# Sending a chunk's normalised rows up to four chunks ahead of the recurrence

## The chip, the cores and the metric

The kernel runs on one core of a Trainium2 chip. The metric is the device time of one execution in microseconds (us). Five engines run their own instruction lists beside each other and meet at semaphores: PE (TensorE, matmuls; PEld is its weight load), DVE (VectorE), ACT (ScalarE), POOL (GpSimd) and SP (which only issues DMAs here).

## The reference, cut to what matters

The input x has 8 sequences of 1024 tokens with 128 features. Every token is normalised, and the normalised token feeds two branches whose results are added to x.

```python
xn = layernorm(x)
x = x + mamba2(xn, ...) + moe(xn, ...)

# mamba2: project xn, causal convolution of 4 taps, silu, then per sequence a
# recurrence over chunks: y = (masked C B^T) Xdt + C state; state = decay * state + B^T (Xdt * decay_to_end)
# gate with silu(z), rms norm, project back to 128 features
# moe: softmax router over 8 experts, the best 2 per token, silu(x Wg) * (x Wu) Wd, weighted sum
```

## The kernel before, in words

**Stages.** The program first computes token statistics, the router and the decays for all 64 chunks (a chunk is 128 tokens; a sequence has SC = 8 chunks and NB = 8 sequences). Then comes the recurrence, 64 chunks one after another (`over_sequences`: sequence 0 written out, sequences 1 to 6 as a loop, sequence 7 written out). Then the experts work on 72 blocks of 256 slots, and at the end the two expert results of each token are summed and stored.

**The link between the branches.** The experts read tokens sorted by expert, from the DRAM tensor `slots_d`. The recurrence stage fills it on the side: for chunk j, ACT writes the normalised rows of the chunk into one of R = 4 buffers (`row`, line 556, signals `xn_done`), POOL adds the token number and weight and the second copy (`prepare_rows`, lines 403, 405, 409), and POOL scatters 128 rows to the slot of each token's first expert and 128 to that of its second (`scatter`, line 414, an indirect DMA that counts on `scat[r]`). A buffer is written again only when its last scatters have landed.

**One chunk of the recurrence.** PE's order in `sequence` is: exponents of the next chunk, `front` of the next chunk (B, C and x transposed; in the last chunk of a group of four it stands at the end, behind `silu`), one tile of the next group's projection (`project`), `project_out` of chunk j-3, `middle` (line 745: the chunk's own part, the part from the state, and the state's increment), `turn_y`, and another projection tile. `middle(j)` waits for `y_done` of chunk j-1 (DVE, line 1096) and for `xde_done` of its own chunk (POOL, line 394). DVE's order is `outputs` of j-1 (lines 1091, 1094, 1096), `skip` and `gate` of j-2, `by_token` of j+1 (`xdt` at line 1075), and the convolution's taps in between (line 999). ACT keeps projected tiles, exponentiates decays, writes the rows, and once in four chunks runs `silu` (line 523) behind a table load. In the last four chunks of the last sequence there is no projection and no tap; there ACT and DVE split the experts' weights into two parts instead (`weights_high`, line 607, and `weights_low`, line 1168).

**POOL in one chunk.** It is one list in order: `state_k` (line 424, the state times its decay, for the next `outputs`), `prepare_rows`, first scatter, `inputs_to_end` for the next chunk (`xde`, line 394), second scatter. So `xde` of chunk j+1 stands behind the rows of chunk j.

**Behind the recurrence.** SP loads slot blocks (line 323) when the last gate is done and all scatters have landed; PE starts the experts with `turn_x` (line 831) and `gate_up` (line 824) when ACT has kept the last output (`o_kept`, line 564).

Of the kernel before, what the change touches and what calls it, by code (L numbers as in the profile page):

```python
# [40 lines left out]
SC = SEQ // P  # L41
# [10 lines left out]
ROW = D + 4  # L52
R = 4
TURN0, TURN1 = 2, MP // R
EPS = 1e-5
EXP_FLOOR = -104.0
MASKED = -1.0e30
# [2 lines left out]
def program(nc, x, ln_w, ln_b, w_in_t, w_dt, conv_w, conv_b, dt_bias, a_log, d_skip, rms_w, w_out_t,  # L60
            router, gate_w, up_w, down_w, out):
    ctx = ExitStack()
    with ctx:  # L63
# [145 lines left out]
        def by_head(t):  # L209
            return t.rearrange("p (h c) -> p h c", h=NH)  # L210

        def tile_ix(nn):
            return bass.ds(nn, 1)

        def per_head(t, nn):

            return t[:, tile_ix(nn), :].rearrange("p a h -> p (a h)").unsqueeze(2).broadcast_to([P, NH, HD])
# [10 lines left out]
        def over_pairs(eng, stages, beside=()):  # L228


            def turn(m, checked):
                for r in range(R):
                    for fn, lag in stages:
                        if not checked or 0 <= m * R + r - lag < MP:
                            fn(m + (r - lag) // R, (r - lag) % R)
                    if not checked:
                        for fn in beside:
                            fn(m - TURN0, r)
# [7 lines left out]
            for m in range(TURN1, -(-(MP + max(lags)) // R)):  # L246
                turn(m, True)

        def is_first(m):
            return isinstance(m, int) and m <= 0  # L250

        def is_last(b):
            return isinstance(b, int) and b == NB - 1
# [96 lines left out]
        def _(pool):  # L350
# [40 lines left out]
            def inputs_to_end(nn, u):  # L391

                pool.wait_ge(xdt_done, nn + 1)
                nc.gpsimd.tensor_tensor(by_head(xde[:, u, :]), by_head(xdt[:, u, :]), per_head(e_end, nn),  # L394
                                        ALU.mult).then_inc(xde_done, 1)

            def prepare_rows(b, j):

                nn, r = b * SC + j, j % R
                if not (is_first(b) and j < R):  # L400
                    pool.wait_ge(slots_done, 1)
                    pool.wait_ge(scat[r], 16 * K * (b * 2 + j // R))
                nc.gpsimd.tensor_copy(rows[:, r, :, D:D + 2],
                                      meta[:, tile_ix(nn), :, :].rearrange("p a k v -> p (a k) v")).then_inc(row_done, 1)
                nc.gpsimd.tensor_copy(slot_st[:, r, :],
                                      slot_i[:, tile_ix(nn), :].rearrange("p a k -> p (a k)")).then_inc(row_done, 1)
                pool.wait_ge(xn_done, nn + 1)
                pool.sem_inc(scatters, 1)
                nc.gpsimd.tensor_copy(rows[:, r, 1, 0:D], rows[:, r, 0, 0:D]).then_inc(row_done, 1)  # L409
                pool.wait_ge(row_done, 3 * (nn + 1))  # L410
                pool.sem_inc(scatters, 1)

            def scatter(r, c):
                nc.gpsimd.indirect_dma_start(  # L414
                    out=slots_d, out_offset=bass.IndirectOffsetOnAxis(ap=slot_st[:, r, c:c + 1], axis=0),
                    in_=rows[:, r, c, :], in_offset=None).then_inc(scat[r], 16)

            def sequence(b):
                for j in range(SC):
                    nn = b * SC + j  # L420
                    if j:

                        pool.wait_ge(state_done, nn)
                        nc.gpsimd.tensor_tensor(by_head(state_k[:, :]), by_head(state[:, :]),  # L424
                                                per_head(e_tot, nn), ALU.mult).then_inc(keep_done, 1)
                    prepare_rows(b, j)
                    scatter(j % R, 0)
                    if not (is_last(b) and j == SC - 1):
                        inputs_to_end(nn + 1, (j + 1) % 2)
                    scatter(j % R, 1)  # L430

            inputs_to_end(0, 0)
            over_sequences(pool, sequence)
# [19 lines left out]
        def _(act_e):  # L453
# [44 lines left out]
            def keep_proj(g6, i, par):  # L498

                act_e.wait_ge(proj_ps, g6 + i + 1)  # L500
                t = ORDER[i]
                A(proj[:, t, HALO:] if t < NCT else group_act(par)[:, t, :], bank[0][:, :], ACT.Identity,  # L502
                  bias=proj_b[:, t:t + 1]).then_inc(proj_done, 1)

            def tap0(g6, i, par):

                act_e.wait_ge(proj_done, g6 + i + 1)
                t = ORDER[i]
                A(group_act(par)[:, t, :], proj[:, t, HALO:], ACT.Identity, bias=cb_c[:, t:t + 1],  # L509
                  scale=taps[:, t, HALO:]).then_inc(tap0_done, 1)  # L510

            def halo(g, par):

                src = proj[:, :, GT:] if par else xw_hi[:, 0:HALO].bitcast(F32).unsqueeze(1).broadcast_to([P, NCT, HALO])
                A(proj[:, :, 0:HALO], src, ACT.Copy).then_inc(halo_done, 1)
                act_e.wait_ge(halo_done, g + 1)

            def silu(g, par):
                act_e.wait_ge(taps_done, (g + 1) * NCT * HALO)
                act_e.wait_ge(proj_done, (g + 1) * NAT)  # L520
                conv, gate = (act[:, (par * NAT + t) * GT:(par * NAT + t + n) * GT]
                              for t, n in ((0, NCT), (NCT, NAT - NCT)))
                A(conv, conv, ACT.Silu).then_inc(silu_done, 1)
                A(gate, gate, ACT.Silu).then_inc(gate_silu, 1)

            def decays(nn, u):

                act_e.wait_ge(dd_done, nn + 1)
                A(l_sb[:, u, :], bank[2][:, :], ACT.Exp).then_inc(l_done, 1)  # L529
# [20 lines left out]
            def row(nn, r, uses):  # L550

                act_e.wait_ge(norm_done, 2)
                if uses is not None:
                    act_e.wait_ge(scat[r], 16 * K * uses)
                t = tile_ix(nn)
                A(rows[:, r, 0, 0:D], x_sb[:, t, :].rearrange("p a d -> p (a d)"), ACT.Identity,
                  bias=nmr1[:, t], scale=r1[:, t]).then_inc(xn_done, 1)

            def keep_out(nn):
                act_e.wait_ge(norm_done, 2)  # L560
                act_e.wait_ge(o_done, nn + 1)
                act_e.wait_ge(xn_done, nn + 1)
                A(x_sb[:, tile_ix(nn), :].rearrange("p a d -> p (a d)"), bank[7][:, 0:D], ACT.Copy)
                A(ssq[:, tile_ix(nn)], bank[7][:, D:D + 1], ACT.Copy).then_inc(o_kept, 1)
# [5 lines left out]
            def sequence(b):  # L570
                first, last = is_first(b), is_last(b)
                for j in range(SC):
                    nn, q, g = b * SC + j, j % GC, j // GC
                    more = not (last and g == 1)
                    nxt, g6 = b * 2 + g + 1, (b * 2 + g + 1) * NAT
                    if not (first and j < 4):
                        keep_out(nn - 4)
                    if not (last and j == SC - 1):
                        decays(nn + 1, (j + 1) % 2)
                    row(nn, j % R, None if first and j < R else b * 2 + j // R)  # L580
                    if more and q == 0:
                        halo(nxt, 1 - g)
                    if more and q < 3:
                        keep_proj(g6, 2 * q, 1 - g)
                    if more and q == 0:
                        tap0(g6, 0, 1 - g)
                    if more and q == 3:
                        silu(nxt, 1 - g)
                    if not (first and j < 2):
                        square(nn - 2, j % 2)  # L590
                    if more and q == 1:

                        tap0(g6, 2, 1 - g)
                    if more and q < 3:
                        keep_proj(g6, 2 * q + 1, 1 - g)
                    if more and q < 2:
                        tap0(g6, 2 * q + 1, 1 - g)
                    if last and g == 1 and q:
                        weights_high(q - 1)
# [257 lines left out]
        def _(dve):  # L857
# [25 lines left out]
            chain(V.tensor_scalar(var, var, 1.0 / D, None, ALU.mult))  # L883
            V.tensor_scalar(t_a, var, EPS, None, ALU.add).then_inc(var_done, 1)
            dve.wait_ge(sq_r1, 1)
# [3 lines left out]
            chain(V.tensor_tensor(t_b, t_b, var, ALU.mult))  # L889
            V.tensor_scalar(q_in, t_b, EPS, None, ALU.add).then_inc(q_done, 1)  # L890
            dve.wait_ge(sq_q, 1)
# [286 lines left out]
            dve.wait_ge(o_kept, NT)  # L1178
            V.tensor_scalar(t_a, ssq, 1.0 / DI, EPS, ALU.mult, ALU.add).then_inc(ms_done, 1)
            dve.wait_ge(rms_sq, 1)  # L1180
# [86 lines left out]
```

## Time and profile before

| what | us |
|---|---|
| median of 3 runs (794.35 to 801.6) | 796.2 |
| the profiled execution | 802.98 |
| its span, first to last instruction | 801.0 |
| PE busy in the span | 645.4 (81%) |
| DVE busy | 591.8 (74%) |
| ACT busy | 467.7 (58%) |
| POOL busy | 458.0 (57%) |

Time is the outer measure; the span is what the profile shows, and the two differ by 2 us that lie around it. The first scatter starts at 123.1 us of the span and the last at 523.1 us; the experts run from 528 to about 752 us. In timeline rows the columns are start, duration, engine, line, operation, output and inputs, count, and in brackets the idle time of that engine just before, with what ended it.

### The profile page before, as it was taken

To read this page: it belongs to the slowest core of one execution; us is meant where nothing else is said; L and a number is where in the kernel's file an instruction comes from. 1 tells how busy PE (TensorE), PEld (TensorE's weight loads), DVE (VectorE), ACT (ScalarE), POOL (GpSimd) and SP (SyncE) were. 2 spreads that over 40 slices of the span, in tenths; PEclk is the share of its full clock that TensorE was granted. 3 is DMA by queue.
4 is the path that set the end of the run, shared out by engine and by line. 5 is a ranking of instruction groups with operands and counts; after the bars stand their busy time and mean duration, and the time that the engine had idled before them with its cause. 6 is when DMAs were issued, how large, how long until landed. Compare 5 with 4: busy or idle time off the path is not lost. (4 is left out here: it accounts for less than half of the span.)

```text
span 801.0 us, 15618 instructions
## 1 busy us (share of the span) xinstructions
PE 645.4 (81%) x3782; PEld 535.4 (67%) x3783; DVE 591.8 (74%) x1486; ACT 467.7 (58%) x966; POOL 458.0 (57%) x615
## 2 busy tenths in 40 slices
PE   0695618898899999898999988779999999999500
PEld 0694306776677777677777776658888888888400
DVE  7787897788987789878998888845666666666223
ACT  0452425687676776787677777535666666666300
POOL 3000006577766677777777777815666666666653
PEclk9999999899998899999999999959999999999855
DMA  9960100000000000000000001513333333334099
GB/s 302 275 146 0 29 0 19 19 27 24 26 22 21 22 21 22 24 25 19 24 22 25 22 25 46 162 34 91 105 108 113 108 105 107 115 101 117 22 289 338
DMA packets 72134, 62.51 MB, mean 78 GB/s; under 512 B 9544, under 2 KB 65231, under 8 KB 72112
## 3 DMA queue, kind: packets, MB, share of 16 engines
q1 hardware_dynamic: 63408, 45.19, 21.1%
q0 software_dynamic: 8704, 17.06, 6.2%
q8 instruction: 9, 0.15, 0.1%
q14 instruction: 13, 0.11, 0.0%
HBM read 30.73 MB, written 32.54 MB: 79 GB/s over the span
## 5 line engine op out<-in xcount | busy, mean ns | idle before, releaser
L440 POOL DMA_INDIRECT moe_d<-raw,slot_st x144 | 141.4, 982 | 92.8 <-issue 90.3
L414 POOL DMA_INDIRECT slots_d<-rows,slot_st x128 | 145.2, 1134 | 64.2 <-POOL rows L409 32.0
L999 DVE SCALAR_TENSOR_TENSOR act<-raw,taps,act 128x512 f32<-128x512 f32 x192 | 157.7, 828 | 9.7 <-ACT act L509 8.2
L394 POOL TENSOR_TENSOR xde<-xdt,e_end 128x256 f32<-128x256 f32 x64 | 45.6, 712 | 134.7 <-DVE xdt L1075 133.2
L745 PE MATMUL bank<-xdt,m_sb 128*128 128x64 f32 x512 | 75.1, 293 | 35.4 <-DVE y_sb L1096 25.9
L623 ACT ACTIVATE l_sb<-bank 128x256 f32<-128x256 f32 x144 | 47.4, 381 | 81.1 <-PE bank L824 81.1
L745 PEld LDWEIGHTS bank<-xdt,m_sb 128*128 128x128 f32 x512 | 66.8, 204 | 39.9 <-DVE y_sb L1096 29.0
L1189 DVE CAST x_hi<-bank 128x256 fp32r<-128x256 f32 x72 | 30.6, 425 | 76.1 <-PE bank L831 70.5
L850 PE MATMUL bank<-act,raw 128*128 x576 | 76.2, 276 | 0.2 <-issue 0.2
L850 PEld LDWEIGHTS bank<-act,raw 128*128 128x128 f32 x576 | 70.0, 192 | 0.5 <-issue 0.5
L824 PE MATMUL bank<-xw_hi,x_hi 128*128 x144 | 64.2, 446 | 4.0 <-DVE x_lo L1191 4.0
L502 ACT ACTIVATE raw<-bank,proj_b 128x512 f32<-128x512 f32 x64 | 44.0, 688 | 33.1 <-PE bank L712 32.5
L1203 DVE SCALAR_TENSOR_TENSOR m_sb<-l_sb,rows,bank 128x256 f32<-128x256 f32 x144 | 62.4, 475 | 1.3 <-ACT l_sb L623 1.3
L1075 DVE TENSOR_TENSOR xdt<-bank,dts 128x256 f32<-128x256 f32 x64 | 26.7, 417 | 48.5 <-PE bank L733 48.5
L568 ACT ACTIVATE sq<-yg 128x256 f32<-128x256 f32 x64 | 26.3, 410 | 57.2 <-DVE yg L1126 57.0
L824 PE MATMUL bank<-xw_lo,x_hi 128*128 x144 | 57.9, 402 | 0.0
L824 PE MATMUL bank<-xw_hi,x_lo 128*128 x144 | 57.7, 401 | 0.0
L509 ACT ACTIVATE act<-raw,cols,taps 128x512 f32<-128x512 f32 x64 | 52.0, 812 | 1.7
L712 PE MATMUL bank<-xw_hi,w_hi 128*128 (+1 forms) x96 | 48.4, 504 | 5.5 <-ACT raw L502 3.2
L529 ACT ACTIVATE l_sb<-bank 128x512 f32<-128x512 f32 x64 | 38.3, 598 | 21.7 <-PE bank L723 21.5
L764 PEld LDWEIGHTS bank<-wo_sb,yg 128*128 128x128 f32 x256 | 35.9, 197 | 20.9 <-issue 19.0
L424 POOL TENSOR_TENSOR state_k<-state,e_tot 128x256 f32<-128x256 f32 x56 | 37.4, 668 | 20.8 <-DVE state L1094 11.4
(231 smaller groups left out, 1717.9 us busy)
## 6 DMA issues: line engine op xcount, KB each, us to landing
slots_d<-rows SPq DMA_DIRECT2D x8, 1188.0 KB, 13.4
rows<-slots_d SPq DMA_DIRECT2D x72, 132.0 KB
act<-moe_d SPq DMA_DIRECT2D x12, 512.0 KB, 7.3
x_sb<-in_x SPq DMA_DIRECT2D x8, 512.0 KB, 6.5
act<-in_x SPq DMA_DIRECT2D x64, 64.0 KB, 2.0
out<-x_sb SPq DMA_DIRECT2D x8, 512.0 KB, 7.2
moe_d<-raw,slot_st POOLq DMA_INDIRECT x144
slots_d<-rows,slot_st POOLq DMA_INDIRECT x128, 2.6
```

What stands on the lines that cost most here:

```text
L394: nc.gpsimd.tensor_tensor(by_head(xde[:, u, :]), by_head(xdt[:, u, :]), per_head(e_end, nn), ALU.mult).then_inc(xde_done, 1)
L414: nc.gpsimd.indirect_dma_start(out=slots_d, out_offset=bass.IndirectOffsetOnAxis(ap=slot_st[:, r, c:c + 1], axis=0), in_=rows[:, r, c, :], ...
L440: nc.gpsimd.indirect_dma_start(out=moe_d, out_offset=bass.IndirectOffsetOnAxis(ap=slot_st[:, r, c:c + 1], axis=0), in_=ym[r][:, c * D:(c + ...
L502: A(proj[:, t, HALO:] if t < NCT else group_act(par)[:, t, :], bank[0][:, :], ACT.Identity, bias=proj_b[:, t:t + 1]).then_inc(proj_done, 1)
L509: A(group_act(par)[:, t, :], proj[:, t, HALO:], ACT.Identity, bias=cb_c[:, t:t + 1], scale=taps[:, t, HALO:]).then_inc(tap0_done, 1)
L623: a = A(l_sb[:, r % 2, c * F:(c + 1) * F], bank[2 + 2 * (r % 2) + c][:, 0:F], ACT.Silu)
L712: m = mm(bank[0][:, :], w[:, c], v[:, bass.ds(b * SW + PADW + half * GT, GT)], start=(a == 0), stop=(a == 2))
L745: mm(bank[5][:, h * HD:(h + 1) * HD], m_sb[:, u, h * P:(h + 1) * P], xdt[:, u, h * HD:(h + 1) * HD], start=True, stop=True)
L824: gu = mm(bank[2 + 2 * (r % 2) + c][:, :], xs[:, r % 2, c * P:(c + 1) * P], w[:, bass.ds(ex * (2 * F), 2 * F)], start=(a == 0), stop=(a == 2))
L850: o = mm(bank[1 + 6 * (r % 2)][:, c * D:(c + 1) * D], ht[r % 2][:, (2 * c + f) * P:(2 * c + f + 1) * P], dn_sb[:, bass.ds(ex * (2 * D) + f ...
L999: V.scalar_tensor_tensor(out=group_act(par)[:, t, :], in0=proj[:, t, k:k + GT], scalar=taps[:, t, k:k + 1], in1=group_act(par)[:, t, :], o ...
L1203: h = V.scalar_tensor_tensor(out=m_sb[:, r % 2, c * F:(c + 1) * F], in0=l_sb[:, r % 2, c * F:(c + 1) * F], scalar=rows[:, r, c, D + 1:D + ...
```

## The change

A function `sent_at(b, j)` says which chunks' rows are sent in turn j of sequence b. In sequence 0 the turns send the chunks 0; 1, 2; 3; 4, 5; 6; 7, 8; 9; 10, 11 (turns 1, 3, 5 and 7 send two, and the last of these belong to sequence 1). In sequences 1 to 6 and in turns 0 to 3 of sequence 7 turn j sends the chunk four ahead. Turns 4 to 7 of sequence 7 send none. ACT's `row` calls move with it. In a turn with two chunks, `xde` of the next chunk stands between the two scatters of the second one.

```diff
+LEAD = SC // 2
...
+        def sent_at(b, j):
+
+            if is_first(b):
+                return [(0, c) for c in range(j + j // 2, j + (j + 1) // 2 + 1)]
+            if is_last(b) and j >= LEAD:
+                return []
+            return [(b, j + LEAD)]
...
                         pool.wait_ge(state_done, nn)
                         nc.gpsimd.tensor_tensor(by_head(state_k[:, :]), by_head(state[:, :]),
                                                 per_head(e_tot, nn), ALU.mult).then_inc(keep_done, 1)
-                    prepare_rows(b, j)
-                    scatter(j % R, 0)
-                    if not (is_last(b) and j == SC - 1):
+                    sent = sent_at(b, j)
+                    for b_, c in sent:
+                        prepare_rows(b_, c)
+                        scatter(c % R, 0)
+                        if c == sent[-1][1] and not (is_last(b) and j == SC - 1):
+                            inputs_to_end(nn + 1, (j + 1) % 2)
+                        scatter(c % R, 1)
+                    if not sent and j < SC - 1:
                         inputs_to_end(nn + 1, (j + 1) % 2)
-                    scatter(j % R, 1)
...
-                    row(nn, j % R, None if first and j < R else b * 2 + j // R)
+                    for b_, c in sent_at(b, j):
+                        row(b_ * SC + c, c % R, None if first and c < R else b_ * 2 + c // R)
```

## Rows read from the trace of the kernel before

**Rows 1.** Busy time by stage: sequence 0, sequences 1 to 6, last four chunks

```profile
core 0: us, PE busy (x) PEld busy (x) DVE busy (x) ACT busy (x) POOL busy (x), PEclk, DMA share, GB/s
119.70:173.40 53.70, 45.95 (x242) 36.03 (x242) 43.14 (x96) 34.60 (x61) 35.60 (x54) 0.94 0.06 20
173.40:478.10 304.70, 278.02 (x1604) 220.03 (x1604) 258.78 (x573) 223.15 (x422) 223.01 (x331) 0.94 0.07 23
...
503.20:523.10 19.90, 15.89 (x104) 14.05 (x104) 16.54 (x39) 9.32 (x24) 15.63 (x28) 0.93 0.39 115
```

**Rows 2.** Waits of POOL from 126.6 to 175.3 us: total, times, longest

```profile
POOL state_k L424 <- DVE state L1094: 3.4, 3, 2.2
POOL xde L394 <- DVE xdt L1075: 3.1, 2, 2.8
POOL state_k L424 <- DVE state L1098: 2.3, 1, 2.3
```

**Rows 3.** Timeline of POOL, turn 1 of sequence 0

```profile
128.83 0.60 POOL L424 TENSOR_TENSOR state_k<-state,e_tot 128x256 f32<-128x256 f32 x1 [2.26 <-DVE state L1098]
129.39 0.64 POOL L403 COPY rows<-meta 128x4 f32<-128x4 f32 x1
...
131.74 1.02 POOL L414 DMA_INDIRECT slots_d<-rows,slot_st  x1 [0.82 <-POOL rows L409]
132.79 0.62 POOL L394 TENSOR_TENSOR xde<-xdt,e_end 128x256 f32<-128x256 f32 x1
133.58 1.28 POOL L414 DMA_INDIRECT slots_d<-rows,slot_st  x1 [0.17 <-issue]
```

**Rows 4.** Timeline of POOL, turns 4 and 7 of the last sequence

```profile
503.24 0.62 POOL L424 TENSOR_TENSOR state_k<-state,e_tot 128x256 f32<-128x256 f32 x1
503.80 0.40 POOL L403 COPY rows<-meta 128x4 f32<-128x4 f32 x1
...
505.36 1.02 POOL L414 DMA_INDIRECT slots_d<-rows,slot_st  x1 [0.82 <-POOL rows L409]
...
507.20 1.01 POOL L414 DMA_INDIRECT slots_d<-rows,slot_st  x1 [0.17 <-issue]
...
521.75 1.03 POOL L414 DMA_INDIRECT slots_d<-rows,slot_st  x1 [0.82 <-POOL rows L409]
523.09 0.97 POOL L414 DMA_INDIRECT slots_d<-rows,slot_st  x1 [0.30 <-issue]
```

**Rows 5.** Timeline of sequence 0, DVE and PE

```profile
133.90 0.41 DVE L1091 TENSOR_TENSOR yo_sb<-bank,e_cs 128x256 f32<-128x256 f32 x1
...
135.02 1.10 PE L745 MATMUL bank<-xdt,m_sb 128*128 128x64 f32 x8 [0.98 <-DVE y_sb L1096]
...
146.67 0.42 DVE L1075 TENSOR_TENSOR xdt<-bank,dts 128x256 f32<-128x256 f32 x1 [4.25 <-PE bank L733]
```

**Rows 6.** Timeline of the end of the last sequence, PE and DVE

```profile
513.05 1.07 PE L745 MATMUL bank<-xdt,m_sb 128*128 128x64 f32 x8 [1.37 <-POOL xde L394]
...
515.08 0.42 DVE L1091 TENSOR_TENSOR yo_sb<-bank,e_cs 128x256 f32<-128x256 f32 x1
...
515.95 0.41 DVE L1096 TENSOR_TENSOR y_sb<-yo_sb,bank 128x256 f32<-128x256 f32 x1
...
518.69 1.08 PE L745 MATMUL bank<-xdt,m_sb 128*128 128x64 f32 x8 [2.64 <-POOL xde L394]
...
518.76 1.23 DVE L1168 TENSOR_TENSOR xw_lo<-raw,xw_hi 128x1024 fp32r<-128x1024 f32 x1 [1.43 <-ACT xw_hi L607]
...
521.02 0.42 DVE L1091 TENSOR_TENSOR yo_sb<-bank,e_cs 128x256 f32<-128x256 f32 x1 [1.03 <-PE bank L749]
...
528.43 0.69 PE L831 MATMUL bank<-ident,rows 128*128 128x128 f32 x2 [0.48 <-ACT tok L564]
```

**Rows 7.** Busy time and granted clock in one microsecond of the end

```profile
520.00:521.00 1.00, 1.00 (x6) 0.70 (x5) 0.00 (x0) 0.00 (x0) 0.94 (x4) 0.63 0.20 68
```

**Rows 8.** Chain that ended last: the first and a later gate_up

```profile
531.81 2.92 PE bank L824 x6
...
543.88 1.40 PE bank L824 x6
```

## The prediction

> **What bounds the kernel now.** I read the stages first, then POOL's waits, then the timeline at the two places where the change alters POOL's list: sequence 0, which gets four more chunks of rows, and the last four chunks, which lose theirs. In the stages [rows 1] POOL is busy 35.6 of 53.7 us in sequence 0. That looks like a third to spare, but busy time leaves out the gaps inside a turn: the 0.82 us between the copies and the first scatter [rows 3] are no wait for another engine. What POOL really has to spare are its waits for DVE: 3.4 + 3.1 + 2.3 = 8.8 us between 126.6 and 175.3 us [rows 2]. These are turns 1 to 7 of sequence 0, so POOL is occupied for 48.7 - 8.8 = 39.9 us in seven turns, 5.7 us a turn, where sequences 1 to 6 take 304.7 / 48 = 6.35 us a chunk [rows 1]. POOL is not the bound there, but it has little room. In the middle of the recurrence DVE comes last: `middle` of chunk 2 starts at 135.02 us on `y_sb` [rows 5], while its other input, `xde`, was done at 132.79 + 0.62 = 133.41 us [rows 3], 1.6 us ahead.
>
> At the end it is the other way round. `middle` of the chunks 6 and 7 waits for POOL's `xde`, 1.37 and 2.64 us [rows 6], because without projection and taps the chunk is shorter than POOL's turn: from 503.24 us to the end of the second scatter, 508.21, POOL works without a wait, 4.97 us [rows 4]. Here POOL bounds the chain, by 4.0 us together.
>
> **The change: turns of the loop.** In sequences 1 to 6 and turns 0 to 3 of sequence 7 the same instructions stand in the same order, only for a later chunk. The buffer that is written again was last scattered four turns earlier, as before. I cost this at nothing, on both sides; no wait is added that was not there.
>
> **The change: sequence 0, what is added.** Turns 1, 3, 5 and 7 get one more set each: three small copies, the gap, two scatters. From the first copy to the first scatter is 2.35 us beside the taps [rows 3] and 1.56 us without them [rows 4]; two scatters with nothing between start 1.34 us apart [rows 4]; the second takes 1.01 to 1.28 us [rows 3, 4]. A set is 1.56 + 1.34 + 1.01 = 3.9 us clean and 2.35 + 1.34 + 1.28 = 5.0 us beside taps. I take 4.2: once POOL is late, PE and then DVE wait, and taps become rarer beside it; that is nearer to the clean row.
>
> Four sets are 16.8 us, and POOL's list of turns 1 to 7 becomes 39.9 + 16.8 = 56.7 us where it had 48.7. If it fills every wait, it ends 8.0 us later; the first wait of 2.3 us lies ahead of turn 1's first set and can't be filled, so the other end is 10.3. The wait of 2.8 us for `xdt` at the boundary of the group (DVE itself stood 4.25 us there [rows 5]) can be filled, since turn 3 then still has its second set to do. I take the lower part, 8.5 us, for the lateness of POOL's list.
>
> Not all of it is lateness of the recurrence. What waits for POOL is `middle`, for `xde`; `state_k` stands ahead of the rows, but is needed only by the next `outputs`. `xde` was 1.6 us early, so the first 1.6 us are free. The next 1.3 us are given back in sequence 1: its turn 0 has no `state_k` (0.6 us [rows 3]), and one turn of 5.7 us against 6.35 us gains 0.65. So 8.5 - 1.6 - 1.3 = 5.6 us stay. They reach the end of the chain thus: `xde` late, `middle` late on PE, behind it in PE's order the second projection tile, behind that on ACT the kept tile and, in turns 3 and 7, `silu`, then `front`, then DVE's `xdt`. Below this the cost may fall to 0, if the single turns between the double ones absorb it (two periods are 12.7 us; a single and a double turn are 5.7 + 5.7 + 4.2 = 15.6 us, so that would need 2.9 us per pair to be hidden); above it is 10.3.
>
> The other added work is small. ACT gets four more `row` calls; it is busy 34.6 of 53.7 us [rows 1], and only the calls ahead of `silu` in turns 3 and 7 lie on the path, inside the 5.6. The eight scatters' data are nothing on DMA engines that are 6% busy [rows 1].
>
> **The change: the last four chunks, what is removed.** POOL's turn shrinks to `state_k` and `xde`, and both waits of `middle`, 4.0 us, go. What is late next? `middle` 6 comes 1.4 us earlier. `outputs` of chunk 6 start at 515.08 us with DVE never idle before it [rows 6], so that point moves only by what POOL's reads cost DVE; I give it 0.4 us. `y_sb` of chunk 6 ends at 516.36, and `middle` 7 can follow at about 516.2 instead of 518.69. Then the weights come: DVE's `weights_low` at 518.76 waits for ACT's `weights_high`, not for POOL, and ends at 519.99 [rows 6]; with the earlier `gate` it may move by half a microsecond. `outputs` of chunk 7, 521.02 before, then start at about 519.4: 1.6 us earlier. The rest, to the first expert block at 528.43, which waits for ACT's last kept output and not for scatters [rows 6], follows in the same steps. So 1.6 us of the 4.0; the ends are 0.5 (the weights' chain doesn't move and paces DVE) and 4.0 (both waits whole). The slot loads on SP come earlier too, but nothing waits for them there.
>
> **The sum.** +5.6 - 1.6 = +4.0 us. The profiled execution took 802.98 us, 801.0 of it in the span, and would take 807.0. It was itself 6.8 us above the median of 796.2, a spread as large as the effect, so I put the difference on the median: 800.2 us, half a per cent slower. Runs of this kernel lie within 1% of each other, 8 us, and that is about what can be told from no change.
>
> **A rule against the change.** The same three copies take 0.8 us longer beside the taps, 2.35 against 1.56 us [rows 3, 4]. The tap instruction at line 999 reads two operands from SBUF. The Trainium skill, "SBUF — State Buffer", section "Who interferes with whom", says that a DVE instruction with two SBUF inputs contends with a GpSimd instruction that reads SBUF, the later one waiting. This trace agrees. By that rule the change takes sets from a stage without taps, where they are cheap, to one with taps, where each would cost 5.0 us; the sum would be that of the second rival below.
>
> **Rivals.**
> The first is that the added sets are hidden: POOL's waits of 8.8 us and the 1.6 us lead of `xde` take them up, and DVE, which never loses a tap, sets the pace as before. Cost 0 to 1 us, gain 1.6: 795.4 us. For it speaks that `middle` could be late by some microseconds while DVE still had taps to do (PE waited for `y_sb` 0.98 us even at 135.02 [rows 5]); against it, that a single and a double turn exceed two chunks by 2.9 us, and that PE's second projection tile, which feeds the taps and `silu`, stands behind `middle`.
>
> The second is on the slower side: POOL becomes the bound of the whole of sequence 0, with every set beside taps. It decides from the point where a pair of turns exceeds two chunks even after the group boundary. 39.9 + 4 x 5.0 = 59.9, that is 11.2 over 48.7, with the unfilled 2.3 us 13.5; less 1.6 and 1.3 it is 10.6, and with the end's 1.6 the kernel is 9.0 us slower: 805.2 us. For it speak the contended copies; against it, that a late POOL thins out the taps.
>
> The third is that the change doesn't do what it says at the end: the scatters go, but the weights' chain paces the last chunks, and only 0.5 us come back or less. With 5.6 in sequence 0 that is 801.3 us.
>
> The fourth is the clock. In the last chunks it fell to the lower of its two levels, 0.63 granted on average in the microsecond from 520 [rows 7], after PE had stood 2.64 us, and the first `gate_up` took 2.92 instead of 1.40 us [rows 6, 8]. If PE, with shorter waits, kept the high level into the experts, two such groups save 3.0 us and the last outputs perhaps 2: 5 us more, 795.2 us. Against it speaks that PE stands again behind the last output, where ACT loads a table. In sequence 0 the opposite can happen: longer waits of PE ahead of `middle`, and a fall; I leave that inside the range.
>
> **How the numbers follow.** Forecast 0.40 (797 to 803), hidden 0.22, dear sets 0.18, no gain at the end 0.12, clock kept 0.08. The likeliest gives 800.2. The low end of the range, 793.5, takes in the hidden case and the kept clock with the measurement's own scatter; the high end, 807, takes in the dear sets. What is left out (full 4.0 us back and nothing paid; a POOL bound and a fallen clock together) is below 2 in 10. Faster by over 1% is below 788.2: only the clock and the hidden case together reach there, 0.03. Slower by over 1% is above 804.2: most of the second rival and the tail of the forecast, 0.16. Within 1%: 0.81.
>
> **What would show it.** In the trace of the changed kernel the last scatter starts near 503 us plus the lateness, not at 523. In sequence 0 `middle` of the chunks 2, 4, 6 and 8 or their neighbours waits for POOL's `xde`, up to 3 us or more each time, and sequence 0 is 5 to 6 us longer than 53.7 us. POOL has no wait for `state` in turns 2, 4 and 6. Sequences 1 to 6 keep 6.35 us a chunk. From `state_k` in turn 4 of the last sequence to the first `turn_x` of the experts, 528.43 - 503.24 = 25.2 us before [rows 4, 6], about 1.6 us are gone, and no `middle` there waits for `xde`. The prediction is wrong if sequence 0 keeps its length, if the loop's chunks change theirs, or if the end loses more than 4 us, which only the clock could bring.

## The result, and the profile after

The changed kernel takes 807.4 us (median of 15 runs, 802.98 to 810.01); 15 runs of the kernel before have a median of 801.6 (794.35 to 807.61). The ratio is 1.0079, 95% interval 1.0053 to 1.0105: 0.8% slower, 4 to 8 us. The prediction had the sign and the order, slower by 4.0 us, but its time of 800.2 us and the end of its range, 807.0, are too low. The profiled executions lie closer together than the medians, 804.55 us against 802.98; what that hides is told below.

Busy time by stage in the changed kernel, columns as in [rows 1]: sequence 0, sequences 1 to 6, and the stretch from `middle` of chunk 60 to `middle` of chunk 63.

```profile
119.70:182.10 62.40, 51.14 (x254) 40.00 (x254) 44.95 (x101) 37.74 (x67) 43.56 (x75) 0.89 0.08 26
182.10:483.10 301.00, 273.56 (x1602) 215.86 (x1601) 256.85 (x573) 223.40 (x424) 220.67 (x333) 0.96 0.07 23
508.70:521.20 12.50, 11.59 (x83) 10.02 (x82) 11.75 (x30) 5.01 (x13) 4.02 (x7) 1.00 0.45 133
```

From the first `xde` (119.79 us) to the ninth (182.09), sequence 0 is 62.3 us long where it was 53.7 [rows 1]. In the last chunks POOL is nearly idle: 4.0 of 12.5 us.

The timeline of POOL, turn 1 of sequence 0 in the changed kernel, answers to [rows 3].

```profile
128.90 0.60 POOL L433 TENSOR_TENSOR state_k<-state,e_tot 128x256 f32<-128x256 f32 x1 [2.25 <-ACT rows L569]
129.46 0.65 POOL L412 COPY rows<-meta 128x4 f32<-128x4 f32 x1
...
131.81 1.02 POOL L423 DMA_INDIRECT slots_d<-rows,slot_st  x1 [0.82 <-POOL rows L418]
133.14 1.13 POOL L423 DMA_INDIRECT slots_d<-rows,slot_st  x1 [0.30 <-issue]
134.27 0.19 POOL L412 COPY rows<-meta 128x4 f32<-128x4 f32 x1
...
135.62 1.17 POOL L423 DMA_INDIRECT slots_d<-rows,slot_st  x1 [0.82 <-POOL rows L418]
136.81 0.62 POOL L403 TENSOR_TENSOR xde<-xdt,e_end 128x256 f32<-128x256 f32 x1
...
182.88 1.11 POOL L423 DMA_INDIRECT slots_d<-rows,slot_st  x1 [0.17 <-ACT rows L569]
```

`xde` of chunk 2 starts at 136.81 instead of 132.79 us, 4.0 us later. The second set's copies take 1.35 us to the scatter, the first set's 2.35, as before. The last row shown ends turn 7 at 183.99 us. In the kernel before turn 7 ended at 175.20:

```profile
174.19 1.01 POOL L414 DMA_INDIRECT slots_d<-rows,slot_st  x1 [0.16 <-issue]
```

PE's `middle` rows show what follows; first the kernel before, chunks 8, 9, 10, 59 and 60 (these rows were not shown yet), then the changed kernel, chunks 2, 6, 8, 9, 10, 59, 60 and 63, and the first block of the experts.

```profile
175.51 1.08 PE L745 MATMUL bank<-xdt,m_sb 128*128 128x64 f32 x8
182.01 1.11 PE L745 MATMUL bank<-xdt,m_sb 128*128 128x64 f32 x8 [1.06 <-DVE y_sb L1099]
188.38 1.11 PE L745 MATMUL bank<-xdt,m_sb 128*128 128x64 f32 x8 [0.46 <-DVE y_sb L1096]
...
498.09 1.10 PE L745 MATMUL bank<-xdt,m_sb 128*128 128x64 f32 x8 [1.04 <-DVE y_sb L1096]
503.18 1.10 PE L745 MATMUL bank<-xdt,m_sb 128*128 128x64 f32 x8 [0.22 <-DVE y_sb L1096]
```

```profile
137.58 1.08 PE L759 MATMUL bank<-xdt,m_sb 128*128 128x64 f32 x8 [3.47 <-POOL xde L403]
...
169.03 1.58 PE L759 MATMUL bank<-xdt,m_sb 128*128 128x64 f32 x8 [2.06 <-POOL xde L403]
...
182.86 1.08 PE L759 MATMUL bank<-xdt,m_sb 128*128 128x64 f32 x8 [0.20 <-POOL xde L403]
189.25 1.10 PE L759 MATMUL bank<-xdt,m_sb 128*128 128x64 f32 x8 [0.95 <-DVE y_sb L1113]
195.62 1.10 PE L759 MATMUL bank<-xdt,m_sb 128*128 128x64 f32 x8 [0.47 <-DVE y_sb L1110]
...
501.04 1.97 PE L759 MATMUL bank<-xdt,m_sb 128*128 128x64 f32 x8 [1.04 <-DVE y_sb L1110]
508.72 1.08 PE L759 MATMUL bank<-xdt,m_sb 128*128 128x64 f32 x8
...
521.15 1.10 PE L759 MATMUL bank<-xdt,m_sb 128*128 128x64 f32 x8 [0.92 <-DVE y_sb L1110]
...
531.42 0.69 PE L845 MATMUL bank<-ident,rows 128*128 128x128 f32 x2 [0.48 <-ACT tok L577]
```

Sequence 0 costs 182.86 - 175.51 = 7.35 us at chunk 8, and 7.24 at the chunks 9 and 10: in this execution next to nothing is given back in sequence 1. Two of the runs below have the same sequence 0 and were profiled too (the lead spent in turns 0 to 3, and the changed kernel again). There chunk 8 starts at 182.51 and 182.54 us, chunk 10 at 194.87 and 194.91: 7.0 us late, of which 0.5 comes back. From chunk 60 to the first block of the experts it is 531.42 - 508.72 = 22.7 us, where it was 528.43 - 503.18 = 25.25: 2.5 us gained, and no `middle` there waits for `xde`.

Between these two, the rows differ by something the change did not make. From chunk 10 to chunk 59 the changed kernel takes 305.4 us, the kernel before 309.7; then chunk 59 starts with 1.97 us for its eight matmuls instead of 1.10 and needs 7.68 us instead of 5.09 to the next. That is PE at the lower of its two levels (0.59 granted on average from 501 to 508.7 us), after the same wait of 1.04 us behind which it stayed at the higher level in the kernel before. Such falls come in some executions at one place and in some at another. All runs list their mean granted clock, and it explains most of the spread: in the 110 runs of the kernel before and the 154 of the others, one common least-squares slope gives 0.45 us less per 0.001 of clock, with 1.2 us of scatter left. (One run of the sets in turns 1 and 5, 809.05 us, belongs to a second, slower state and is left out.) I therefore give, beside each ratio, the difference to the kernel before at equal mean clock, from that line, with its 95% half-width. For the changed kernel it is +5.0 +- 0.6 us. Its mean clock is 0.9346, and 0.9367 in the kernel before, so by that line about 1 us of the loss goes with the lower clock. The line is a fit over whole runs and no experiment with the clock, and a difference at equal clock leaves out what a change itself does to the clock; the ratio holds both.

### The profile page after: what moved, and what is told of

It reads as the page before. It is cut to its first block and busy times, and to the rows that moved or that the text cites. A ratio compares the mean times of both kernels' runs of the same rounds, so it can differ in the third digit from the quotient of the medians.

```text
span 802.8 us, 15618 instructions
## 1 busy us (share of the span) xinstructions
PE 644.7 (80%) x3782; PEld 533.4 (66%) x3783; DVE 589.5 (73%) x1486; ACT 467.8 (58%) x966; POOL 449.8 (56%) x615
## 5 line engine op out<-in xcount | busy, mean ns | idle before, releaser
L403 POOL TENSOR_TENSOR xde<-xdt,e_end 128x256 f32<-128x256 f32 x64 | 43.3, 676 | 135.6 <-DVE xdt L1089 134.2
L433 POOL TENSOR_TENSOR state_k<-state,e_tot 128x256 f32<-128x256 f32 x56 | 35.3, 630 | 24.9 <-DVE state L1108 14.6
```

## Experiments

My theory after reading the trace: the cost is POOL's late `xde` in sequence 0, the gain is `xde` that is no longer late at the end, and the two are separate. Rivals: the end is worth nothing (the weights' chain); the order inside a double turn does it; the sets cost the same wherever they stand.

| kernel | ratio (95%) | us at equal clock |
|---|---|---|
| lead 4, spent in turns 0 to 3 | 1.0070 (1.0036 to 1.0103) | +4.4 +- 0.7 |
| `xde` in the first set | 1.0083 (1.0048 to 1.0118) | +4.6 +- 0.7 |
| lead 2, sets in turns 0, 3 | 0.9984 (0.9951 to 1.0018) | -0.5 +- 0.7 |
| lead 2, sets in turns 1, 5 | 1.0028 (0.9991 to 1.0065) | +1.9 +- 0.7 |
| no lead, `xde` first at the end | 0.9981 (0.9944 to 1.0019) | -0.6 +- 0.7 |
| lead 1, `xde` first at the end | 0.9973 (0.9939 to 1.0007) | -0.3 +- 0.7 |
| lead 4, sets in turns 0, 3 | 1.0079 (1.0042 to 1.0116) | +4.7 +- 0.7 |
| end alone | 0.9989 (0.9956 to 1.0022) | -1.3 +- 0.7 |
| sequence 0 alone | 1.0176 (1.0137 to 1.0214) | +9.9 +- 1.0 |
| changed kernel again | 1.0091 (1.0056 to 1.0127) | +5.0 +- 0.7 |
| changed, copies on ACT | 1.0042 (1.0014 to 1.0070) | +2.1 +- 0.7 |
| lead 2, copies on ACT | 1.0008 (0.9975 to 1.0041) | -0.4 +- 0.7 |

**The lead spent in turns 0 to 3.**

```diff
-            if is_last(b) and j >= LEAD:
-                return []
+            if is_last(b):
+                return [(b, j)] if j >= LEAD else []
```

> The lead of four chunks is built in sequence 0 as in the changed kernel, but spent in turns 0 to 3 of the last sequence; turns 4 to 7 send their own chunk as before the change. Theory: the two halves are separate. Sequence 0 costs its 7 us (middle of chunk 8 starts 7 us later than before), middle of chunks 62 and 63 waits for xde again (1 to 3 us each) and the end gives nothing back: 7 to 9 us over the kernel before, 2 to 3 us over the changed one. Rival (the weights' chain paces the last chunks, so the removal there was worth nothing): the same time as the changed kernel, 6 us over the kernel before.

Measured: the time of the changed kernel, as the rival said. The trace shows the theory's waits all the same:

```profile
510.38 1.08 PE L759 MATMUL bank<-xdt,m_sb 128*128 128x64 f32 x8
...
519.22 1.08 PE L759 MATMUL bank<-xdt,m_sb 128*128 128x64 f32 x8 [0.36 <-POOL xde L403]
525.21 1.08 PE L759 MATMUL bank<-xdt,m_sb 128*128 128x64 f32 x8 [2.93 <-POOL xde L403]
535.07 0.66 PE L845 MATMUL bank<-ident,rows 128*128 128x128 f32 x2 [1.57 <-DMA rows<-slots_d]
```

The end, from `middle` of chunk 60 to the first block, takes 24.7 us, 2.0 more than in the changed kernel, and the first block waits for its slots besides. Turns 0 to 3 without rows are 0.55 us shorter. That leaves 1.4 us to see, and -0.6 +- 0.9 was seen. This run does not decide; the end alone, below, does.

**xde in the first set.**

```diff
-                        if c == sent[-1][1] and not (is_last(b) and j == SC - 1):
+                        if c == sent[0][1] and not (is_last(b) and j == SC - 1):
```

> In a turn with two sets, xde of the next chunk stands between the two scatters of the first set, not of the second; all counts are those of the changed kernel. Theory (middle is late because xde stands behind the second set): no middle of sequence 0 waits more than 0.5 us for xde, sequence 0 costs at most 3 us in place of 7, and the kernel lies within 3 us of the kernel before. Rival (POOL's list is too long as a whole, the order within a turn doesn't matter): sequence 0 still 6 to 8 us longer, the time that of the changed kernel.

The rival held. The waits are as long as before, one chunk later (chunks 3, 7 and 9):

```profile
143.61 1.10 PE L759 MATMUL bank<-xdt,m_sb 128*128 128x64 f32 x8 [3.54 <-POOL xde L403]
...
174.19 1.08 PE L759 MATMUL bank<-xdt,m_sb 128*128 128x64 f32 x8 [2.56 <-POOL xde L403]
...
188.51 1.58 PE L759 MATMUL bank<-xdt,m_sb 128*128 128x64 f32 x8 [1.84 <-POOL xde L403]
```

So it isn't that `xde` stands behind the second set. POOL's list is late, and what is put ahead in one turn is late in the next.

**Two sets, in turns 0 and 3, and in turns 1 and 5.** In both the last sequence sends two chunks ahead in turns 0 to 4, nothing in turns 5 and 6, and its own chunk in turn 7. The edit shown is the first; the second has 1 and 5 in the place of 0 and 3.

```diff
+LEAD = 2
...
+                more = [j > 0, j > 3].count(True)
+                return [(0, c) for c in range(j + more, j + more + 1 + (j in (0, 3)))]
+            if is_last(b) and j >= 5:
+                return [(b, j)] if j == SC - 1 else []
```

> A lead of two chunks: sequence 0 sends a second set in turns 0 and 3 only, where POOL waited for other engines in the kernel before; in the last sequence turns 5 and 6 send none and turn 7 sends its own chunk. Theory (a set costs nothing where POOL waited, and only the sets of turns 5 and 6 delayed the end): sequence 0 at most 1 us longer than before, middle of chunks 62 and 63 does not wait for xde, 2 to 3 us faster than the kernel before. Rival (each set costs 7 / 4 = 1.8 us wherever it stands): sequence 0 is 3.6 us longer, the kernel 1 us slower than before.

> As the lead of two chunks, but the second sets stand in turns 1 and 5 of sequence 0, where the changed kernel's middle waited 3.47 and 2.06 us for xde. Theory (the place decides): sequence 0 is 4 to 6 us longer than before, 3 us or more over the lead of two built in turns 0 and 3; 1 to 3 us slower than the kernel before. Rival (each set costs the same everywhere): the same time as the lead built in turns 0 and 3.

The ratios' intervals overlap; at equal clock the place is worth 2.4 +- 1.0 us, less than the 3 expected but not the same. Neither beats the kernel before by more than the measurement tells. With sets in turns 0 and 3 the chunks 1 to 3 are hardly late: `middle` of chunk 3 at 140.64 us, 141.36 before. But chunk 8 starts at 177.07 and chunk 10 at 190.92, 1.6 and 2.5 us late where at most 1 was expected (with a granted clock of 0.77 from chunk 9 to 10); that takes up the 2.3 us that the end gains (22.9 us in place of 25.25). With turns 1 and 5 chunk 8 is 10.1 us late (185.63), in an execution with a granted clock of 0.74 from chunk 4 to chunk 9. In both, the eight matmuls of chunk 4 took 1.97 us, at the lower level, so these two traces do not price the place; only the times do.

**xde first at the end, with no lead, and with a lead of one.**

```diff
+                    early = is_last(b) and j >= GC
+                    if early and j < SC - 1:
+                        inputs_to_end(nn + 1, (j + 1) % 2)
                     prepare_rows(b, j)
                     scatter(j % R, 0)
-                    if not (is_last(b) and j == SC - 1):
+                    if not early:
                         inputs_to_end(nn + 1, (j + 1) % 2)
```

> The kernel before with one thing else: in turns 4 to 7 of the last sequence POOL does xde of the next chunk ahead of the turn's rows and scatters. Nothing is sent ahead, sequence 0 is untouched. Theory (the end was late because xde stood behind the scatters; POOL's list of four turns has room): middle of chunks 62 and 63 no longer waits for xde, the end is 1 to 2.5 us shorter, sequence 0 keeps its length, and the kernel is 1 to 2 us faster than before. Rival (POOL's list is too long there as well, as it was in sequence 0 with xde in the first set): the wait moves to the state's decay or the slot loads behind the last scatter, and the time stays within 0.5 us of before.

> A lead of one chunk, built by a second set in turn 0 of sequence 0 alone, where POOL waited 3.6 us in all; turns 0 to 6 of the last sequence send the next chunk, turn 7 none, and in turns 4 to 7 xde stands ahead of the rows. Theory: sequence 0 costs 0 to 1 us, the end gives 2 to 2.5 us, and the kernel is 1.5 to 2.5 us faster than before at the same granted clock. Rival: a set costs 1.8 us anywhere, so that gain and cost cancel.

The edit shown is that of the kernel with no lead.

Without a lead the rival's other wait appears. No `middle` waits for `xde`, but the scatters end as late as ever, and the first block of the experts now waits for its slots:

```profile
529.33 0.66 PE L834 MATMUL bank<-ident,rows 128*128 128x128 f32 x2 [0.80 <-DMA rows<-slots_d]
```

From `middle` of chunk 60 (504.62 us) that is 24.7 us, 0.5 gained. With one set sent ahead the slots are no wait any more, and the end takes 23.6 us, 1.7 gained; but its one extra set, in turn 0, is not free: chunk 8 starts at 176.17 us, 0.7 later than before, and chunk 10 at 190.07, 1.7 later, with a granted clock of 0.88 between them. Both times lie below the kernel before, and neither by more than the measurement tells; the 1.5 to 2.5 us expected of the second were not reached at equal clock.

**Four sets in turns 0 and 3.**

```diff
-                return [(0, c) for c in range(j + j // 2, j + (j + 1) // 2 + 1)]
+                return [(0, c) for c in ([0, 1, 2], [3], [4], [5, 6, 7], [8], [9], [10], [11])[j]]
```

> The lead of four chunks with the same four extra sets, but two of them in turn 0 and two in turn 3 of sequence 0. Theory (what counts is how much of POOL's list fits into its own waits): the 2.3 us that POOL waited ahead of turn 1 are filled too, so its list ends about 6.5 us late in place of 8.8, sequence 0 is about 5 us longer in place of 7, and the kernel is 2 to 3 us faster than the changed one. Rival (each delayed xde costs by itself): xde of chunks 1 and 4 is late by two sets each, and the time is that of the changed kernel or worse.

The theory missed: the time is that of the changed kernel. `middle` of chunk 1 waits 5.28 us and that of chunk 4 waits 4.04 us for `xde`, and chunk 10 starts at 196.72 us, no earlier than with the sets spread. The wait of 2.3 us ahead of turn 1 was filled, but a long turn makes a chunk late at once, and the eight matmuls behind both waits take 1.94 us, at the lower level. Filling waits is not enough; both the length of the list and what stands right behind a set count.

**The end alone.** It leaves out the expert branch of the last 512 tokens.

```diff
...
-                    prepare_rows(b, j)
-                    scatter(j % R, 0)
+                    send = not (is_last(b) and j >= GC)
+                    if send:
+                        prepare_rows(b, j)
+                        scatter(j % R, 0)
...
```

> The end's half alone: the kernel before, with no rows and scatters at all in turns 4 to 7 of the last sequence. It leaves out the expert branch of the last 512 tokens (their two expert results are set to zero at the start by two more DMAs); the experts' blocks stay as many. Sequence 0 is untouched. Theory (the removal is worth what the waits for xde allow, 1.6 us by the forecast, 2.5 by the trace of the changed kernel): 1.5 to 2.5 us faster than before. Rival (the weights' chain paces the last chunks): within 0.5 us of before.

At equal clock 1.3 +- 0.7 us faster, a little under the 1.5 to 2.5 expected; the plain ratio alone does not tell it from nothing. The traces do. From `middle` of chunk 60 at 506.29 to the first block at 529.53 us the end takes 23.24 us here, and 23.24 again with `xde` in the first set, with four sets in turns 0 and 3, and in the changed kernel run again. With the old end it takes 25.25 in the kernel before and 25.23 with sequence 0 alone, the next experiment. All traces of kernels that send fewer rows in these chunks lie between 22.4 and 23.6 us. So the removal is worth about 2 us, and the rival of no gain falls.

**Sequence 0 alone.**

```diff
...
+            if is_first(b) and j % 2:
+                return [j - 1, j]
+            return [j]
...
```

> Sequence 0's half alone: the kernel before, where turns 1, 3, 5 and 7 of sequence 0 first send the previous chunk's rows once more (the same rows to the same slots, so the result is unchanged). Four extra sets in the turns of the changed kernel, no lead, and the end as before. Theory (four sets cost what the trace of the changed kernel shows for sequence 0): 7 us slower than before. Rival (about 1.3 us a set, as the equal-clock differences of the other variants suggest): 5 us.

Dearer than both expected, and not a clean half. The repeated rows go into the buffer that was scattered one turn ago, and ACT has to wait for that scatter to land, which the changed kernel does not. ACT's waits between 126 and 185 us of this kernel:

```profile
ACT rows L577 <- DMA slots_d<-rows,slot_st: 9.5, 4, 3.7
```

These 9.5 us in four waits are the experiment's own. It bounds the cost from above and no more.

**The changed kernel again.**

> The changed kernel itself beside its two halves. Theory: its difference is the sum of the two halves, 5 to 6 us over the kernel before. Rival (the halves interact, for instance through the granted clock): more than 1.5 us off that sum.

It repeats: +5.0 us both times at equal clock. The halves add up to 9.9 - 1.3 = 8.6, 3.6 us more; but as one half was not clean, that does not show that they interact.

**Shorter sets: ACT writes both copies in sequence 0.**

```diff
...
+                if is_first(b):
+                    pool.wait_ge(row_done, 2 * (nn + 1))
+                else:
+                    nc.gpsimd.tensor_copy(rows[:, r, 1, 0:D], rows[:, r, 0, 0:D]).then_inc(row_done, 1)
...
+                for c in range(2 if both else 1):
+                    w = A(rows[:, r, c, 0:D], x_sb[:, t, :].rearrange("p a d -> p (a d)"), ACT.Identity,
+                          bias=nmr1[:, t], scale=r1[:, t])
...
```

> The changed kernel, where in sequence 0 ACT writes both copies of a chunk's rows and POOL's copy of 128x128 is gone from the 12 sets of that sequence; the loop and the end are the changed kernel's. Theory (the cost is how far POOL's list in sequence 0 is too long): a set is 0.3 to 0.8 us shorter on POOL, eleven of them make its list 3 to 5 us shorter, the window to the middle of chunk 10 is 3 to 4 us shorter than with the changed kernel, the kernel 2 to 4 us faster than it. Rival (place and number of the sets decide, not POOL's occupation, or ACT's extra half microsecond per set takes the room): the window and the time within 1 us of the changed kernel.

> The lead of two chunks with its extra sets in turns 0 and 3, and ACT writing both copies in sequence 0. Theory: sequence 0 keeps the length it has in the kernel before (POOL's list has two sets more and ten copies less, 7.3 - 3 to 5 us over about 9 us of waits), the end gives its 1.5 us, and the kernel is 1 to 3 us faster than before. Rival: within 0.7 us of the lead of two without that, half a microsecond faster than before at equal clock.

The first met the theory: 3.0 us faster than the changed kernel at equal clock, with the same sets in the same turns. `middle` of the chunks 2 and 6 waits 0.66 and 0.77 us in place of 3.47 and 2.06 (1.8 and 2.1 in the two other traces of this sequence 0), that of chunk 3 waits 0.77:

```profile
136.10 1.07 PE L764 MATMUL bank<-xdt,m_sb 128*128 128x64 f32 x8 [0.66 <-POOL xde L403]
141.30 1.08 PE L764 MATMUL bank<-xdt,m_sb 128*128 128x64 f32 x8 [0.77 <-POOL xde L403]
...
167.14 1.08 PE L764 MATMUL bank<-xdt,m_sb 128*128 128x64 f32 x8 [0.77 <-POOL xde L403]
...
193.57 1.10 PE L764 MATMUL bank<-xdt,m_sb 128*128 128x64 f32 x8
```

Chunk 10 (the last row) starts 2.05 us earlier than in the changed kernel, in an execution whose clock in that stretch was lower, 0.86 against 0.91. That is less than the 3 to 4 us expected of this window. POOL's list of turns 1 to 7, without its waits for other engines, is 48.6 us long instead of 52.6. So POOL's occupation is a cause, shown by taking part of it away; and ACT's added rows are not what costs most, as ACT writes twelve copies more here. For the lead of two it brought nothing more: -0.4 us, where 1 to 3 us faster was expected, as its rival said.

## Why the prediction was wrong, step by step

**What bounds the kernel.** Right at both places: `xde` was ahead in sequence 0 and late in the last chunks, and the change turned both round.

**The base: the step that put the time out of the range.** "I put the difference on the median of 796.2." That median was of three runs; fifteen give 801.6. Of the 7.2 us between 800.2 and 807.4, 5.4 are this base and 1.8 the change. On the median of fifteen the forecast of +4.0 is 805.6, inside the range. I had the warning in hand: the profiled execution, 6.8 us above the median, was not an outlier, and the three runs spread over 7 us. The sum should have stayed on the profiled execution, or the range should have carried the doubt of the base on top of that of the change.

**The price of a set.** 4.2 us taken; turn 1 grew from 6.03 us (128.83 to 134.86 [rows 3]) to 9.98 (128.90 to 138.88), 3.95 us, and it was the dearest. The single turns behind got shorter: turn 2 from 6.32 us to 5.13, turn 6 from 6.22 to 5.41. In all, POOL's list of turns 1 to 7, without its waits for other engines, grew from 39.9 us to 52.6, by 12.7 and not by 16.8. The second set's copies ran clean, in a gap between two taps. The Trainium skill's rule in "SBUF — State Buffer", "Who interferes with whom", agrees with the row of the first set (2.35 us beside the taps). The second rival's dear sets did not come.

**The lateness of POOL's list: right by luck.** 8.5 us forecast. Turn 7 ended at 183.99 us instead of 175.20: 8.8. But the forecast was 16.8 us added less 8.3 us of waits filled, and both terms were some 4 us too large: 12.7 were added, and POOL kept 2.3 + 2.5 of its 8.8 us of waits:

```profile
POOL state_k L433 <- DVE state L1108: 2.5, 2, 1.3
POOL state_k L433 <- ACT rows L569: 2.3, 1, 2.3
```

**What is given back: the mis-sized term.** 8.5 - 1.6 - 1.3 = 5.6 was forecast, 7.2 measured. The lead of `xde` was worth 8.8 - 7.35 = 1.45 us, as counted. But of the 1.3 us that POOL's list could regain in sequence 1, 0.1 came back by chunk 10 in this execution and 0.5 in the two others. POOL did catch up, and no `middle` after chunk 8 waits for it; but by then the others were late too, by the path that the prediction named. ACT's `silu` ahead of chunk 8 starts 7.05 us later, and PE, which did not wait for it before, waits (the kernel before, then the changed one):

```profile
170.05 1.91 ACT L523 ACTIVATE act<-act 128x2048 f32<-128x2048 f32 x1
```

```profile
177.10 1.91 ACT L536 ACTIVATE act<-act 128x2048 f32<-128x2048 f32 x1
179.06 0.49 PE L745 MATMUL bank<-act 128*128 128x128 f32 x2 [1.27 <-ACT act L536]
```

DVE's first tap of the next group starts at 184.57 us instead of 177.53. A queue that catches up gives time back only while it alone is late.

**The clock in sequence 0.** I left the opposite of the fourth rival inside the range. To chunk 10 the granted clock was 0.95 before and 0.91 in the changed kernel:

```profile
119.70:188.38 68.68, 59.41 (x326) 46.78 (x325) 57.12 (x126) 46.27 (x84) 46.89 (x70) 0.95 0.07 21
```

```profile
119.70:195.62 75.92, 63.04 (x326) 49.28 (x325) 57.44 (x126) 47.79 (x88) 54.59 (x90) 0.91 0.08 26
```

The other two traces with the old sequence 0 (no lead, end alone) have 0.95 as well, the other two with the new one 0.91 and 0.93. So PE, with longer waits for `xde` (3.47 and 2.06 us) in its way, ran at the lower level more often. That the waits made it fall was not tested, and how much of the 7.2 us it makes is not shown: `middle` of chunk 8 waits last for `xde` in all three traces, 0.20, 1.30 and 1.83 us.

**The end.** 1.6 us forecast; 1.3 +- 0.7 measured by itself at equal clock, 2.0 in four other traces, 2.5 in the profiled execution. What was said to be late next was late next: `outputs` of chunk 62 came 0.6 us earlier against chunk 60, and the weights followed. One reading was wrong: DVE did stand before these `outputs`, 0.30 us at 513.87 for ACT's half of the weights, so the weights' chain had a part already there. The third rival falls. The fourth didn't happen: the first block's matmuls are at the lower level again (0.63 us or more each, where the next block's take about 0.40). The slot loads, which I called harmless, are so with rows sent ahead; without it they become the next wait.

**The loop.** Nothing was forecast for sequences 1 to 6. The two profiled executions differ there by 3.7 us, 301.0 against 304.7 [rows 1], the changed one shorter, at 0.96 against 0.94 of granted clock. No instruction order changed there, and from chunk 10 to chunk 56 the two other traces with the new sequence 0 take 290.4 and 291.9 us, the kernel before 290.9. The sum of the parts, +7.2 - 2.0 = 5.2 us, agrees with +5.0 +- 0.6 at equal clock and lies inside the ratio's 4.2 to 8.4 without the loop.

**Signs I gave.** POOL was to have no wait for the state in turns 2, 4 and 6: right for 2 and 6, wrong for 4 (1.17 us). `middle` of the chunks 2, 6 and 8 waited for `xde`, that of chunk 4 and its neighbours did not in this trace. Sequence 0 was to be 5 to 6 us longer and is 8.6, first `xde` to ninth. The last scatter starts at 507.6 us and not at 523, as forecast. The first rival, all hidden, falls.

Open stays why spending the lead in turns 0 to 3 cost no more than spending it in 4 to 7, and how far the clock's falls in sequence 0 follow from the waits or would come anyway.

## What to carry to other kernels

Before work is moved from a late stage to an early one, count the engine's whole list there, gaps included, against its waits, and be slow to credit a later catch-up: once the other engines have been held up, most of the lateness stays. Making the moved work shorter paid more here than putting it elsewhere, and moving half as much paid most: a lead of two had an end as short (22.9 us) and was 5.5 us faster at equal clock. And where the runs of one kernel spread more than the effect, do not put the difference on the median of three, and give, beside the ratio, the difference at equal granted clock.

## What the runs showed of the hardware

PE's clock falls in one execution and not in another behind the same wait: 1.04 us of standing before chunk 59 in both kernels, then 1.97 us for eight matmuls in one and 1.10 in the other, and 2.6 us more to the next chunk. Over all runs, 0.001 more of mean granted clock goes with 0.45 us less of this kernel's time. Indirect scatters of 128 rows issued one behind the other start 1.3 us apart on POOL, and 0.82 us pass on POOL between its last copy and the first scatter that waits for it.
